# Feed forward: another order of ScalarE's work within a slot

**Trace summary.** How to read it: one execution, slowest core, us unless ns; L and a number is a source line. 1 busy time by engine, 2 the same in 40 slices (tenths; PEclk the granted TensorE clock), 3 DMA queues, 4 the chain that set the end, 5 groups by cost and what they waited for, 6 DMA issues and landing times. The chain is left out here.

```text
span 4089.9 us, 72231 instructions
## 1 busy us (share of the span) xinstructions
PE 3290.0 (80%) x17496; PEld 2641.4 (65%) x17496; DVE 2615.4 (64%) x8548; ACT 1143.9 (28%) x3219; POOL 1670.7 (41%) x2163
## 2 busy tenths in 40 slices
PE   8966412888888888888889688888828999999998
PEld 8942102656555555556566487878727888888887
DVE  1124466898888898888985336666635555555554
ACT  0013201333333333333333245454511111111111
POOL 1024200333333333333344347677663554455544
PEclk9975555998999899998999799999959999999999
DMA  6745300000000000000000123333233443443333
GB/s 235 265 147 155 107 0 3 19 20 18 19 20 18 18 20 17 19 19 20 19 21 25 50 64 89 93 88 95 71 89 73 75 71 62 70 73 64 67 60 47
DMA packets 215487, 256.35 MB, mean 63 GB/s; under 512 B 44625, under 2 KB 192114, under 8 KB 214322
## 3 DMA queue, kind: packets, MB, share of 16 engines
q1 hardware_dynamic: 114241, 113.95, 10.4%
q0 software_dynamic: 51200, 64.02, 9.5%
q10 hardware_dynamic: 49937, 77.23, 5.5%
HBM read 116.77 MB, written 140.41 MB: 63 GB/s over the span
## 5 line engine op out<-in xcount | busy, mean ns | idle before, releaser
L1619 POOL DMA_INDIRECT out_rows<-ex_ans,ex_token x256 | 398.9, 1558 | 498.4 <-DVE ex_ans L1711 387.3
L1665 ACT ACTIVATE ex_sil<-ex_bank 128x512 f32<-128x512 f32 x256 | 153.3, 599 | 872.2 <-PE ex_bank L1738 872.2
L891 DVE SCALAR_TENSOR_TENSOR mx_cv<-mx_vb,mx_cw,mx_cv 128x120 f32<-128x120 f32 x1008 | 348.2, 353 | 0.7
L1750 PE MATMUL ex_bank<-ex_w,ex_ht 128*128 128x192 f32 x2048 | 342.9, 326 | 0.0
L1750 PEld LDWEIGHTS ex_bank<-ex_w,ex_ht 128*128 128x128 f32 x2048 | 336.0, 190 | 4.9
L1089 PE MATMUL mx_bank<-mx_ident,mx_ring 96*120 96x96 f32 x840 | 122.0, 284 | 248.7 <-DVE mx_t L860 244.4
L851 DVE TENSOR_SCALAR mx_t<-mx_ring,mx_n 96x122 f32 (+1 forms) x840 | 266.0, 317 | 79.0 <-DVE mx_ring L855 28.5
L855 DVE SCALAR_TENSOR_TENSOR mx_ring<-mx_z,mx_d,mx_ring (+1 forms) x840 | 289.3, 344 | 39.0 <-DVE mx_z L853 28.8
L853 DVE SCALAR_TENSOR_TENSOR mx_z<-mx_z,mx_s,mx_t 96x122 f32 (+1 forms) x840 | 286.6, 341 | 38.0 <-DVE mx_t L851 17.1
L1684 DVE TENSOR_TENSOR ex_ht<-ex_sil,ex_bank 128x512 f32<-128x512 f32 x256 | 174.3, 683 | 204.7 <-ACT ex_sil L1665 204.7
L751 ACT ACTIVATE mx_vt<-mx_cv 128x360 f32<-128x360 f32 x112 | 56.3, 503 | 801.2 <-DVE mx_cv L891 801.2
(11 more groups left out here) (237 smaller groups left out, 8233.4 us busy)
## 6 DMA issues: line engine op xcount, KB each, us to landing
slots<-tk_empty ACTq DMA_DIRECT2D x8, 4224.0 KB, 14.4
ex_z<-slots SPq DMA_DIRECT2D x64, 528.0 KB, 4.3
nm_h<-h_rows SPq DMA_DIRECT2D x28, 360.0 KB, 4.1
x_rows<-nm_x ACTq DMA_DIRECT2D x28, 360.0 KB, 4.7
x_t<-nm_xts ACTq DMA_DIRECT2D x28, 360.0 KB, 5.1
mx_xts<-x_t SPq DMA_DIRECT2D x112, 90.0 KB, 2.4
mx_xin<-x_rows SPq DMA_DIRECT2D x112, 90.0 KB, 1.9
x_rows<-mx_x ACTq DMA_DIRECT2D x112, 90.0 KB, 1.7
```

The source lines that it names most:

```text
L891: ins = eng.scalar_tensor_tensor(cv[:, p, f, :], vb[:, p, f, tap:tap + L], cw[:, f, tap:tap + 1], cv[:, p, f, :], ALU.mult, ALU.add)
L1619: eng.indirect_dma_start(out=out[:, :], out_offset=IndirectOffsetOnAxis(ap=token[:, p, j:j + 1], axis=0), in_=ans[:, p, j, :], in_offset=N ...
L1750: ins = eng.matmul(o, ht[:, p, f, 128 * j:128 * j + 128], w2[:, px, f, :], start=(f == 0), stop=(f == NH - 1))
```

**Old kernel.**

| | before |
|---|---|
| median of 3 runs | 4094.38 us (4079.64 to 4098.67) |
| profiled execution | 4091.67 us, span 4089.9 us |
| mean granted TensorE clock | 0.892 |
| TensorE matmul busy | 3290.0 us (80%) |
| VectorE busy | 2615.4 us (64%) |
| GpSimd busy | 1670.7 us (41%) |
| ScalarE busy | 1143.9 us (28%) |
| feed forward: first to last GELU activation | 2346.3 to 2962.1 us |

**Reference program.**

```python
x = x + _mixer(_rmsnorm(x, norm1_w), ...)
h = _rmsnorm(x, norm2_w)
x = x + (gelu(h @ ff_w1 + ff_b1) @ ff_w2 + ff_b2)      # rows of 192, 768 hidden
h = h_rows + x                                          # residual of the whole block
# routing for the experts, on the layer-normed rows
logits = xf @ gate_w.T
top_p, top_i = top_k(softmax(logits), 2)
buf = zeros(...).at[safe].set(x_rep)                    # rows scattered to expert slots
z = 2.0 * buf * rsqrt(mean((2.0 * buf) ** 2) + 1e-6)    # what the experts read
```

**Modification.** ScalarE's list of parts is put in another order. No lag, no instruction and no wait of a part is changed.

```diff
@@ feed_forward, @block.scalar @@
-                turns(eng, NG, [(0, squares), (1, kept), (3, x3_kept), (4, zrow), (1, gelu), (4, weights), (0, scaled)], peeled=2)
+                turns(eng, NG, [(0, squares), (1, kept), (0, scaled), (3, x3_kept), (1, gelu), (4, zrow), (4, weights)], peeled=2)
```

**Estimate beforehand.** The prediction took a ScalarE-GpSimd ring to bound the feed forward stage: 22 turns, each 6.5 us longer, give 143 us, plus some 5 us for the lower clock. It forecast 4242 us, between 4205 and 4275.

**Effect.** Slower: a run takes 4.1% more time than it did.

The changed kernel takes 4257.16 us (median of 4 runs, 4251.47 to 4261.29) against 4090.65 us before (median of 4 runs): a ratio of 1.0408, 95% interval 1.0379 to 1.0437, 166.5 us slower.

A forecast was written before the change was run, and what follows sets the result against it.

The forecast's parts named there:

- the ring: Feed forward stage: zrow releases norm, then scatters, r, scaled, activations and next zrow; about 29.2 us a turn against 22.7.
- GpSimd's part of a turn: GpSimd from the start of norm to r ready: 17.8 us, less some 0.5 us of waiting for VectorE's places.
- ScalarE's part of a turn: ScalarE's kept transposes, rows, activations and scaled rows together take 11.6 us, in any order.
- 5 us in all: A few activations fed at the lower clock add some 5 us.
- Turns and slot: Slots 5 to 27, where scatters and scales both run: some 22 turns, each 6.5 us longer, 143 us.
- The two old waits no longer count: TensorE's waits for first activation (40.6 us) and scaled rows (26.2 us in 22 slots) stop counting, as TensorE idles.
- TensorE sets the pace: In the feed forward stage before the change, TensorE sets the pace, with slots of 22.7 us, 3.0 us of each waiting.
- The strongest way to the other side: GpSimd already lags a slot, norm is not held, only two waits vanish: 66 us less, 4028 us; faster by over 0.5%: 0.04.

**Why the prediction was right.**

Forecast were 4242 us, 4205 to 4275, slower; measured were 4257.16 us, 166.5 us slower than before.

**The main cause: a ring between ScalarE and GpSimd that the two moves of the change close together.** GpSimd's norm of a slot (group s-2) must wait until the rows of group s-4 have read the scale that norm is about to overwrite, for q has two buffers. The change puts those rows behind the six activations, and puts the scaled rows, which wait for r (the scale that GpSimd computes for them), ahead of the activations. So rows release norm; behind norm GpSimd issues eight scatters and only then computes r; r releases the scaled rows; behind them in ScalarE's order stand the activations and the next rows. A turn takes 30.9 us, where a slot took 22.7 before, and it sets the slot for 22 slots. With that one link cut (scales kept in a tile of their own, ScalarE's order as changed) the kernel took 4042.7 us instead of 4257.2. The Trainium skill, "Trainium Architecture — The Big Picture", section "Inside one NeuronCore", says that the engines run streams of their own and synchronize only through semaphores; the trace agrees, with 14.1 us a slot in which ScalarE stands before r while the rows that norm needs queue behind it.

**Neither half does it.** The forecast said that the ring needs both moves. With the scaled rows moved ahead of the activations and nothing else the kernel took 4077.0 us, with the rows (zrow) moved behind the activations and nothing else 4118.5 us, the kernel before beside them 4087.5 us.

**GpSimd's part of a turn: forecast 17.3 us, measured 16.8.** Taken from one slot of before, less 0.5 us for a wait that would vanish; 1.0 us vanished.

**ScalarE's part of a turn: forecast 11.6 us "in any order", measured 13.5.** This is the term that was mis-sized. The six activations took 7.9 us, not the 6.0 us of before, because they are fed by matmuls, and TensorE has now waited 10 us when it goes on. In the changed kernel's timeline of TensorE:

```profile
2742.00 0.77 PE L1456 MATMUL ff_bank<-ff_xt_low_rest,ff_w_head 128*128 128x480 f32 x1 [10.40 <-ACT ff_gt L1294]
2742.57 0.60 PE L1456 MATMUL ff_bank<-ff_xt_low_head,ff_w_rest 128*128 128x480 f32 x1
...
2746.52 0.37 PE L1456 MATMUL ff_bank<-ff_xt_low_head,ff_w_rest 128*128 128x480 f32 x1
```

The first ten matmuls, 2742.00 to 2746.17, take 4.2 us, most of them 0.60 us each in the records; later ones take 0.38. Stretches of the slot before it (us, busy of each engine, granted clock, DMA) show which level that is:

```profile
2712.00:2714.00 2.00, 2.00 (x7) 1.65 (x6) 0.54 (x5) 0.32 (x1) 0.00 (x0) 0.50 0.68 168
...
2716.00:2718.00 2.00, 2.00 (x13) 1.75 (x11) 0.00 (x0) 1.06 (x3) 0.00 (x0) 1.00 0.00 0
```

A granted clock of 0.50 is 1.2 GHz, of 1.00 2.4 GHz: 7 matmuls in 2 us against 13. The forecast gave 5 us in all for this; at 1.9 us a turn it was about 42 us in 22 turns, an estimate from these two slots. The Trainium skill, "TensorE: Matmul & The Clock Gate", section "Part 1: The HAM clock gate", has the array at half its clock after idling and at the full one again once it is busy; the trace agrees (0.50 right after the wait, 1.00 later in the same slot).

**Turns and slot: forecast 22 turns of 29.2 us against 22.7, which is 143 us; measured 22 turns of 30.9 us against 22.7, which is 180 us.** The number of turns was right. Part of the excess was given back outside the ring: the first slots, ahead of any scatter, are 9.9 us shorter in sum, and the end of the stage 5.8 us. The forecast had no term for either. With its 5 us for the clock it had 148 us for the turns: 32 us too few there, and 16 us too many for the two ends. What was left put the time 15 us above the point given, inside the range, so the sum came out better than its terms, and that part is luck.

**"The two old waits no longer count".** Right for the wait for the scaled rows, 1.2 us a slot before and absent after. The other, for the first activation, was not replaced but grew, from 1.8 to 10.1 us a slot: it is where the ring shows on TensorE.

**"TensorE sets the pace".** Right by its share (433.2 us busy of the 500 us from 2400 to 2900 us), but not the whole of it. In every slot before the change ScalarE waited for TensorE's transposes of x3 (184.5 us in 22 slots) and TensorE for ScalarE's scaled rows (26.2 us in 22): these two already formed a ring, 10.8 us of TensorE's parts and 12.0 us of ScalarE's in the mean. The forecast took the 22.7 us from the count of slots, so its sum did not suffer.

**The strongest way to the other side, that GpSimd lags so far behind that norm is not held,** did not happen: norm waited for the rows 24 times, 232.4 us in all.

**What to carry to other kernels.**

Before a part is moved within an engine's list, walk each wait of it and of all that now stands behind it round through the other engines until it comes back to the same list: what returns one slot later is a ring, and its length is a floor under the slot, whatever the busy shares say. Two moves that are each nearly free can close a ring together, and a cure that reorders another engine's list can close the next one (with GpSimd's scatters put ahead of norm in the changed kernel, a ring through VectorE of 32.0 us a slot, 4312 us); giving the value that is waited for a buffer of its own opened the ring here without closing a longer one, and paid more (4043 us) than either order did. Take durations within a ring at the clock that TensorE will have after its wait, not at the clock that the trace of before shows.

**What the runs showed that was not expected.**

- Cutting one wait made the order that had cost 166 us into one that is 1.1% faster than the kernel before. The link was in the kernel before as well, but cost little: idle time of norm that ended with z was 14.5 us, 2 times, in the whole kernel.
- The lower clock lengthened a turn: of its 30.7 us, 1.9 us is the slower restart after TensorE's wait.
- With the rows moved late and nothing else, a slot took 23.9 us, and 22 us were expected. The trace lays 1.1 us of the 1.2 us over the slot of before to TensorE's part of its ring with ScalarE, done at a lower granted clock (0.81 against 1.00 in the slots compared). Left open is what brings the lower clock there: TensorE waits 1.4 us a slot for VectorE's places in that kernel, and no run took that wait away.
